# The last local transformer in 21 steps, each feed-forward inside one step

**Profiler page.** The page is one execution under the profiler, slowest core; times in us unless marked ns, Lnnn a source line. Parts: engine busy times, 40 slices in busy tenths (PEclk is TensorE's granted clock), DMA queues, the critical chain, the costliest instruction groups (busy, mean ns, idle before and its releaser), DMA issues. The chain is left out here.

```text
span 3138.8 us, 44431 instructions; the slowest of 8 cores (3093.8 to 3138.8 us)
## 1 busy us (share of the span) xinstructions
PE 2537.2 (81%) x13650; PEld 1685.5 (54%) x13650; DVE 1878.7 (60%) x5131; ACT 1683.4 (54%) x4006; POOL 870.2 (28%) x850
## 2 busy tenths in 40 slices
PE   4898588864995256799999999694579999899996
PEld 1222366651223145456555556473368788778775
DVE  3884577754542999357777777413355555665564
ACT  1687376731551122167777777332256666776673
POOL 4110544411000488200000000000154545454450
PEclk6899799975775678579999999896577888988898
DMA  5110200002000022311011110100100000000000
GB/s 101 18 8 1 66 1 1 1 1 84 1 1 18 25 61 63 77 25 24 15 26 26 26 26 20 54 1 16 59 22 22 15 21 16 28 29 8 8 1 4
DMA packets 69651, 80.20 MB, mean 26 GB/s; under 512 B 8781, under 2 KB 55546, under 8 KB 68218
## 3 DMA queue, kind: packets, MB, share of 16 engines
q1 hardware_dynamic: 66570, 72.13, 9.2%
q10 hardware_dynamic: 2592, 4.72, 0.4%
q0 software_dynamic: 256, 0.52, 0.1%
HBM read 54.49 MB, written 22.74 MB: 25 GB/s over the span
## 5 line engine op out<-in xcount | busy, mean ns | idle before, releaser
L611 PE MATMUL l2a_att_ps<-l2a_att_kT,l2a_att_qT 68*128 68x512 f32 (+3 forms) x1280 | 530.7, 558 | 19.2 <-DMA l2a_att_kT<-l2a_k_node 19.2
L611 PEld LDWEIGHTS l2a_att_ps<-l2a_att_kT,l2a_att_qT 68*128 68x128 f32 x1280 | 237.6, 201 | 230.2 <-issue 205.8
L685 ACT ACTIVATE l2a_att_other<-l2a_att_ps 128x512 f32<-128x512 f32 (+1 forms) x320 | 163.7, 522 | 241.1 <-PE l2a_att_ps L611 241.1
L754 DVE TENSOR_TENSOR l2a_att_s<-l2a_att_ps,l2a_att_other 128x512 f32<-128x512 f32 (+1 forms) x320 | 186.1, 596 | 169.0 <-ACT l2a_att_other L685 169.0
L1327 DVE CUSTOM_DVE_ANT_0 l3f_layers_s<-l3f_layers_ps,l3f_layers_mask 128x160 f32<-128x160 f32 x384 | 109.1, 321 | 170.7 <-PE l3f_layers_ps L1169 161.6
L759 DVE CUSTOM_DVE_ANT_0 l2a_att_s<-l2a_att_s,mask 128x384 f32<-128x384 f32 (+2 forms) x192 | 171.4, 892 | 25.7 <-issue 0.5
L581 POOL COPY l2a_att_weight<-l2a_weight 128x12 f32<-128x12 f32 x16 | 8.4, 528 | 637.2 <-PE l2a_att_ps L642 637.0
L1118 PE MATMUL l3f_layers_ps<-l3f_layers_wqkv,l3f_layers_hT 128*128 128x512 f32 x288 | 163.5, 712 | 15.6 <-DMA l3f_layers_wqkv<-in_L_ffn_Wqkv 15.0
L1190 PE MATMUL l3f_layers_ps<-l3f_layers_v,l3f_layers_pT 128*128 128x64 f32 x768 | 153.4, 285 | 23.7 <-ACT l3f_layers_pT L1303 23.7
L1837 DVE CUSTOM_DVE_ANT_0 l0a_att_dump<-l0a_att_ps,l0a_att_bias 128x1024 f32<-128x1024 f32 x128 | 153.3, 1218 | 27.7 <-PE l0a_att_ps L1682 23.9
L1289 ACT ACTIVATE l3f_layers_s<-l3f_layers_s,l3f_layers_low 128x160 f32<-128x160 f32 x384 | 160.2, 418 | 16.4 <-DVE l3f_layers_low L1327 13.4
(11 more groups left out here) (588 smaller groups left out, 6350.7 us busy)
## 6 DMA issues: line engine op xcount, KB each, us to landing
l3f_layers_wqkv<-in_L_ffn_Wqkv SPq DMA_DIRECT2D x6, 1536.0 KB
l2a_k<-l2a_route_k_stage SPq DMA_DIRECT2D x8, 1024.0 KB, 6.5
l2a_att_kT<-l2a_k SPq DMA_DIRECT2D x16, 512.0 KB
l2a_q<-l2a_route_q_stage SPq DMA_DIRECT2D x6, 1024.0 KB
l2a_att_qT<-l2a_q SPq DMA_DIRECT2D x16, 384.0 KB
l2f_w<-in_L_ffn_W SPq DMA_DIRECT2D x2, 2048.0 KB
l3f_layers_wo<-in_L_ffn_Wo SPq DMA_DIRECT2D x6, 512.0 KB, 4.1
l0a_att_bias<-l0a_vec SPq DMA_DIRECT2D x16, 128.5 KB
```

Of the source, the lines that this page charges most:

```text
L611: mm = pe.matmul(banks[:, c, 0:w], qT[b][0:K, at:at + P], kT[b][0:K, c * L + k0:c * L + k0 + w], start=True, stop=True)
L685: act.activation(other[:, use % 2, 0:w], unit_banks(use)[:, 1, 0:w], ACT.Copy).then_inc(other_ready, 1)
L754: dve.tensor_tensor(x[:, k0:k0 + w], banks[:, 0, 0:w], other[:, use % 2, 0:w], ALU.min).then_inc(unit_read, 1)
```

**Timings so far.**

| | before |
|---|---|
| time, median of 3 (lowest to highest) | 3112.0 us (3108.5 to 3133.95) |
| profiled execution: its time, its span | 3140.79 us, 3138.8 us |
| spans of the eight cores | 3093.8 to 3138.8 us |
| mean granted clock, die 0 and die 1 | 0.856, 0.835 |

**Reference program.**

```python
def _layer(x, Wqkv, qs, ksc, Wo, g, bln, W1, b1, W2, b2):      # 6 layers
    h = shift_tokens(x)                      # second half of the features from the row before
    q, k, v = split(h @ Wqkv)                # 16 heads of 64
    q, k = l2norm(q) * qs, l2norm(k) * ksc
    q, k = rotate_by_position(q, k)
    # windows of 32 rows; a query sees keys j with i - 32 <= j <= i
    x = x + softmax(mask(8 * q @ k.T)) @ v @ Wo
    h = shift_tokens(x)
    h = layer_norm(h) * g + bln
    a, gate = split(h @ W1 + b1)
    return x + (a * gelu(gate)) @ W2 + b2
```

**Patch.** The steps come from a list (`plan`), and for each step it is said which of its parts are done: `keys` (q, k and v of the tile), `rows` (its attention and output projection) and `ffn`. Worked through by `rows_needed` for 4 tiles, 6 layers and a window of 32, the layers have 4, 4, 4, 3, 3 and 3 tiles: 21 steps, 21 with keys, 20 with rows (layer 2, tile 0 has none) and 19 with a feed-forward (layer 2, tile 0 and layer 5, tile 1 have none). So that the same tiles are left out on every core, the cores at the start of a sequence now hold their own rows in tiles 2 and 3 as well; position and mask tables are moved there on the chip, by the core's number. The waits' counts go by what has been done (`done(..., n)`).

The whole feed-forward of a tile now runs one step behind, in the step of the next tile's attention: output projection in pair 1, first transposition in pair 3, `normalise` in pair 4, second transposition in pair 5, gate and value in pair 6, down projection in pair 7. The shift of the rows ahead moves from pair 7 to behind the pairs, and all q and k projections to the very end. The closing normalisation is done for two tiles instead of four, and stored twice. The first local transformer keeps its order.

```diff
+            dve.tensor_copy(core[:], core_id[:])
+            dve.drain()
+            for b in range(BATCH):
+                dve.tensor_scalar(first_of_batch[:, b:b + 1], core[:], float(b * SHARE), None, ALU.is_equal)
+            dve.drain()
+            dve.tensor_tensor(S.at_start[:], first_of_batch[:, 0:1], first_of_batch[:, 1:2], ALU.add)
+            dve.drain()
+            dve.tensor_scalar(S.inside[:], S.at_start[:], -1.0, 1.0, ALU.mult, ALU.add)
+            for i, n in enumerate((OWN, OWN // 2)):
+                dve.tensor_scalar(S.row_shift[:, i:i + 1], S.at_start[:], float(-n), None, ALU.mult)
...
-    N = depth * TILES
+    N = len(plan)
+    step_of = {x: n for n, x in enumerate(plan)}
...
+    close = G == 8
     behind = {"q": -2, "k": -2, "v": -1, "qT": -1, "kT": -1, "oT": 1, "wo": 1, "rows": 1, "norm": 2, "gate": 2, "value": 2, "down": 2}
     q_turns, k_turns, values = ([(what, c) for c in range(NC)] for what in ("qT", "kT", "v"))
-    if G == 8:
-        ffn_at = {"norm": 1, "gate": 3, "value": 4, "rows": 5, "down": 6}
-        aux[G - 1], aux[G] = q_turns, projected[:2] + k_turns + values + projected[2:]
+    if close:
+        behind |= {what: 1 for what in ("norm", "gate", "value", "down")}
+        ffn_at = {"rows": 3, "norm": 5, "gate": 6, "value": 6, "down": G - 1}
+        aux = [[] for _ in range(G + 1)]
+        aux[0], aux[1] = [("oT", c) for c in range(NC)], [("wo", 0)]
+        aux[G - 1], aux[G] = q_turns, k_turns + values + projected
     else:
         ffn_at = {"norm": 1, "gate": 2, "value": 3, "rows": 3, "down": G}
         aux[G] = [("down", 0)] + projected + q_turns + k_turns + values
@@ -906,13 +927,27 @@
         if g < G:
             aux[g].append((what, 0))
 
+    part_of = {what: "keys" for what in ("q", "k", "v", "qT", "kT")}
+    part_of |= {what: "rows" for what in ("oT", "wo")}
+    part_of |= {what: "ffn" for what in ("rows", "norm", "gate", "value", "down")}
...
-        return 0 <= n - behind[what] < N
+        return 0 <= n - behind[what] < N and needed[part_of[what]][n - behind[what]]
...
-        return 0 <= n < N, present(n, "v"), present(n, "wo")
+        return 0 <= n < N and needed["rows"][n], present(n, "v"), present(n, "wo")
...
             def body(n):
                 pairs, prep, out = parts(n)
 
                 def shift_tokens(m):
 
-                    if m >= TILES:
-                        act.wait_ge(x_ready, m + 1 - TILES)
-                    x0 = m % TILES * P
-                    act.activation(hT[m % 2][0:64, :], S.xT[0:64, x0 + 1:x0 + 1 + P], ACT.Copy)
-                    act.activation(hT[m % 2][64:P, :], S.xT[64:P, x0:x0 + P], ACT.Copy).then_inc(hT_ready, 1)
+                    l, t = plan[m]
+                    if l:
+                        act.wait_ge(x_ready, done(ffn_before, step_of[l - 1, t] + 1))
+                    shifted(hT[m % 2], S.xT, t).then_inc(hT_ready, 1)
 
                 def shift_rows():
 
                     act.wait_ge(*is_copied(n, ("wo", 0)))
-                    x0 = (n - 1) % TILES * P
-                    act.activation(fT[0:64, :], xm[0:64, x0 + 1:x0 + 1 + P], ACT.Copy)
-                    act.activation(fT[64:P, :], xm[64:P, x0:x0 + P], ACT.Copy).then_inc(fT_ready, 1)
+                    shifted(fT, xm, plan[n - 1][1]).then_inc(fT_ready, 1)
...
-                    if present(n, "q") and g == G - 1:
+                    if present(n, "q") and g == G - 1 and not close:
                         shift_tokens(n + 2)
-                    if out and g == ffn_at["rows"]:
+                    if present(n, "rows") and g == ffn_at["rows"] - close:
                         shift_rows()
                     for it in body_items(n, g):
                         copy_out(n, it)
...
+                if present(n, "q") and close:
+                    shift_tokens(n + 2)
...
+                dve.wait_ge(consts, 32)
+                moves = ((rope_sb[:, :, EDGE:nt], rope_sb[:, :, 0:nt - EDGE]), (band_sb[:, EDGE], band_sb[:, 0]))
+                for there, at_start in moves:
+                    dve.tensor_scalar(there, there, S.inside[:, 0:1], None, ALU.mult)
+                dve.drain()
+                for there, at_start in moves:
+                    dve.scalar_tensor_tensor(out=there, in0=at_start, scalar=S.at_start[:, 0:1], in1=there, op0=ALU.mult, op1=ALU.add).then_inc(placed, 1)
...
-                ffn_steps = {1: [("norm", affine)], 4: [("value", gated)], 6: [("down", add_down)], G: [("rows", normalise)]} if G == 8 else \
+                ffn_steps = {4: [("rows", normalise)], 5: [("norm", affine)], 6: [("value", gated)], G - 1: [("down", add_down)]} if close else \
                     {1: [("norm", affine)], 3: [("value", gated)], G: [("down", add_down), ("rows", normalise)]}
...
-                    if out and g == NC + 1:
+                    if out and g == (1 if close else NC + 1):
...
+def rows_needed(nt, depth, window):
+
+    plan, keys, rows, ffn = [], [], [], []
+    least = nt * P - OWN
+    for l in reversed(range(depth)):
+        of_keys, of_rows, of_ffn = ([t for t in range(nt) if (t + 1) * P > least - back] for back in (window + 1, 1, 0))
+        plan = [(l, t) for t in of_keys] + plan
+        keys, rows, ffn = [True for t in of_keys] + keys, [t in of_rows for t in of_keys] + rows, [t in of_ffn for t in of_keys] + ffn
+        least -= window + 2
+    return plan, {"keys": keys, "rows": rows, "ffn": ffn}
...
 def local_transformer(nc, S, name, a, prefix, nt, depth, heads, window, weights, out=None):
 
     wqkv, wo, w1, w2 = (a[prefix + k] for k in weights)
+    if out is None:
+        plan = [(l, t) for l in range(depth) for t in range(nt)]
+        needed = {part: [True] * len(plan) for part in ("keys", "rows", "ffn")}
+    else:
+        plan, needed = rows_needed(nt, depth, window)
     local_transformer_phase(nc, S, f"{name}_layers", nt, depth, heads, window, wqkv, a[prefix + "q_scale"], a[prefix + "k_scale"],
-                            wo, w1, w2, a[prefix + "vecs"], a[f"rope{window}"], a[f"band{window}"])
-    finish_phase(nc, S, f"{name}_end", None, 0, None, None, out, nt, turn=out is None, out_stored=S.out_stored)
+                            wo, w1, w2, a[prefix + "vecs"], a[f"rope{window}"], a[f"band{window}"], plan, needed)
+    if out is None:
+        finish_phase(nc, S, f"{name}_end", None, 0, None, None, None, nt)
+    else:
+        output_phase(nc, S, f"{name}_end", out, nt)
...
+def output_phase(nc, S, name, out, nt):
+
+    n, first = OWN // P, nt - OWN // P
+    with ExitStack() as ctx:
+        sb, sem, ps = phase_tools(nc, ctx, name)
+        r, y = sb("r", [P, n, E]), sb("y", [P, n, E])
+        stats, mv = sb("stats", [P, n, 6]), sb("mv", [P, n, 2])
+        var, rstd, tmp = sb("var", [P, n]), sb("rstd", [P, n]), sb("tmp", [P, n])
+        turned, y_ready = sem("turned"), sem("y_ready")
+        block = ctx.enter_context(nc.Block())
+
+        @block.sync
+        def _(sp):
+            sp.wait_ge(y_ready, 1)
+            for place in range(nt // n):
+                sp.dma_start(out[place * OWN:(place + 1) * OWN, :].rearrange("(t p) d -> p t d", p=P), y[:]).then_inc(S.out_stored, 16)
+            sp.wait_ge(S.out_stored, 16 * (nt // n))
+
+        @block.tensor
+        def _(pe):
+            for j in range(n):
+                at = 1 + (first + j) * P
+                mm = pe.transpose(ps[:, 2, j * P:(j + 1) * P], S.xT[:, at:at + P], S.ident[:])
+            mm.then_inc(turned, 1)
+
+        @block.vector
+        def _(dve):
+            dve.wait_ge(turned, 1)
+            dve.tensor_tensor(r[:], ps[:, 2, 0:n * P].rearrange("p (t d) -> p t d", t=n), S.x_tok[:, first:nt, :], ALU.add)
+            dve.drain()
+            for t in range(n):
+                dve.bn_stats(stats[:, t, :], r[:, t, :])
+            dve.drain()
+            for t in range(n):
+                dve.bn_aggr(mv[:, t, :], stats[:, t, :])
+            dve.drain()
+            dve.tensor_copy(var[:], mv[:, :, 1])
+            dve.tensor_tensor(r[:], r[:], bcast(mv[:, :, 0], 2, E), ALU.subtract)
+            dve.drain()
+            rsqrt(dve, var[:], rstd[:], tmp[:], EPS)
+            dve.tensor_tensor(y[:], r[:], bcast(rstd[:], 2, E), ALU.mult).then_inc(y_ready, 1)
```

More of the change, by code:

```diff
@@ L12 @@
 I32 = mybir.dt.int32
+U32 = mybir.dt.uint32
 AX = mybir.AxisListType.X
@@ L907, in local_transformer_phase, with done, first @@
             aux[g].append((what, 0))
+    part_of = {what: "keys" for what in ("q", "k", "v", "qT", "kT")}
+    part_of |= {what: "rows" for what in ("oT", "wo")}
+    part_of |= {what: "ffn" for what in ("rows", "norm", "gate", "value", "down")}
+    keys_before, rows_before, ffn_before = ([sum(needed[part][:n]) for n in range(N + 1)] for part in ("keys", "rows", "ffn"))
+    EDGE = nt - OWN // P if not all(needed["ffn"]) else None
+    def done(before, n):
+        return before[min(max(n, 0), N)]
+    def first(m, part):
```

(66 more changed lines are left out.)

93 lines of the change are left out of this document (50 added, 43 removed).

**After the run.** The kernel now needs 1.1% more time.

| | before | changed |
|---|---|---|
| time, median (lowest to highest) | 3110.25 us (3100.49 to 3133.95) | 3141.98 us (3136.2 to 3188.25) |
| ratio, 95% interval | | 1.0106 [1.0065, 1.0148] |
| profiled execution: its time, its span | 3140.79 us, 3138.8 us | 3137.7 us, 3135.9 us |
| TensorE instructions | 13650 | 12856 |

The kernel is 1.1% slower, with 6% fewer matmuls. Executions in which the cores of one die are held at a lower clock are left out of all ratios; where a median includes one, the undisturbed times are given with it.

The account below looks back on a forecast made before the run. The prediction took TensorE's matmul queue to bound the last local transformer (busy 132.8 of 140 us). From 3112 us it took 120 saved, added 44 for waits and 2 for tables and stores: 3038 us, range 2988 to 3080.

Parts of the forecast that it names:

- 46 us coming back: Last local transformer: 44 us from waits for the moved layer norm, plus 2 us for tables by core and extra stores.
- What goes: Last local transformer: omitted whole steps, one step's attention and two feed-forwards save about 120 us in all.
- three whole steps: Last local transformer: three of 24 steps vanish at 33.2 us each, saving 100 us.
- the step without attention: Layer 2, tile 0 keeps only keys and values; of 25 us of attention, 16 saved, as GpSimd's rotation is then exposed.
- two feed-forwards: Last local transformer: two more feed-forwards are left out, saving about 5 us.
- TensorE hides 2 of the 3.7 us and waits about 2: Pairs 4 and 5: about 2 us of TensorE work precedes the layer norm wait; 2.5 us a step lost, 48 us.
- A little returns as granted clock: Last local transformer: TensorE rests more, so its granted clock rises and the 48 us loss becomes 44 us.
- The price of a step, 33.2 us: Last local transformer: additions to xm from 2347.2 to 3111.4 us, 764.2 us over 23, give 33.2 us a step.
- The counter-case: TensorE stands through 9 of 15 us of the feed-forward's chain in 19 steps: 171 us back, 3165 us; slower 0.04.

**Why the prediction was wrong.**

The forecast was 3038 us, range 2988 to 3080; measured were 3141.98 us, ratio 1.0106 [1.0065, 1.0148], slower instead of faster.

**The main cause.** The feed-forward was pulled into one step, and with it the 15 dependent VectorE instructions of its layer norm were put where nothing was left in TensorE's in-order queue to do before the transposition of their result. TensorE stood 6.7 us once a step (87.7 us in 13 steps), and the wait also drew its clock down. With the arithmetic of the layer norm cut to one instruction and all else as changed, the kernel took 3034.63 us, 107 us less. With the old order and the same number of steps it took 3001.49 us, some 141 us less (143 us from the first to the last addition to xm, the attention's sum). So the order cost about 141 us, 107 of them through the layer norm's arithmetic, and this was more than the 102 to 114 us that the omitted steps brought. The forecast had 46 us coming back.

**What goes: near in sum, wrong in one term.** The forecast was 120 us: 100 for three whole steps, 16 for the step without attention, 5 for two feed-forwards. In the old order this amount of work less made the kernel 0.9634 of before [0.9588, 0.9681], 114 us; from the first to the last addition to xm, on cores whose clock did not stay at 0.81, it was 101.5 us less (622.0 against 723.5). Three steps of 32 us are 96 of these. The step without attention was worth about 1 us there and not 16: with a step on either side it took 94.4 us, where the same three took 95.7 us with all their parts. In the changed kernel the three took 101.3 us against 121.5 for three ordinary ones, so there it saved 20 us, but from a step that had become longer. The two feed-forwards were not measured alone. That the sum came near is partly luck.

**TensorE hides 2 of the 3.7 us and waits about 2: wrong, and this is the step that failed.** The forecast took the length of the arithmetic from a step in which it ran free, 3.7 us, and credited TensorE with about 2 us of products and scores in front of the wait, so that it would wait about 2 us. The 2 us of work were there (2698.0 to 2700.05 us), but TensorE had finished them before the arithmetic began at 2700.36: its rows had been ready since 2696.6 us, and VectorE's queue first held the last steps of q's and k's norms, the minima and a copy. So nothing covered the arithmetic, and the wait was 6.1 us in this step and 6.7 on average. And the arithmetic took 5.4 to 7.1 us in an ordinary step instead of 3.7, because GpSimd was turning k by position at that moment. One instruction on 128x1 numbers lasted 1.78 us instead of 0.16 and ended with GpSimd's. With GpSimd held back until the layer norm was done, the arithmetic took 3.8 to 4.1 us, TensorE's wait fell to 4.7 us a step and the ratio from 1.0106 to 0.9995, about 35 us. (The kernel before had this too: in its timeline on core 5 the arithmetic took 5.7 us in five of the 24 steps, where nobody waited for it.) The Trainium skill, SBUF — State Buffer, section Summary: rules for kernel authors, says that of a VectorE instruction with two SBUF inputs and a GpSimd instruction that reads SBUF the second one fully blocks until the first is through. The trace agrees: GpSimd's had begun at 2701.77 us and VectorE's at 2701.91, and they ended 0.02 us apart.

**A little returns as granted clock: wrong in sign.** The forecast let 4 of 48 us return because TensorE rests more. TensorE stood from 2700.1 to 2706.2 us; the clock fell from 1.00 to 0.50 (2.4 to 1.2 GHz) at 2704.1 us and came back only at 2710.9 us. Over the whole block (2340 to 3100 us) the granted clock was 0.96 on the six cores without long stretches at 0.81 in the kernel before, and 0.88 on every core of the changed one. In one step of 202 matmuls TensorE was busy 31.08 us, against 28.24 us in the old order at clock 1.00: 2.8 us lost to the clock beside 5.2 us to idling. The forecast had 2.5 us for both, the runs 8.1. The Trainium skill, TensorE: Matmul & The Clock Gate, section HAM oscillation — how this bites in real kernels, describes this pattern, a pause in every round that makes each round begin at the lower clock; this trace agrees, once a step, with VectorE's chain as the pause.

**The price of a step, 33.2 us: a mixed number.** It was read on a core that ran at 0.81 for long and included the short last steps. On a core without such stretches the ordinary steps were 31.5 to 33.4 us apart. For the saving this error is small, 4 us in three steps. But it hides a part of the loss: against such a core the new order costs 8 us a step, where core 5, with 34.8 us in most of its steps before, shows 6.

**The counter-case** in the forecast was nearer: TensorE standing through 9 us of the feed-forward's chain in each step, 171 us back, 3165 us. Slower by over 1% was given 0.04. The runs gave 8.1 us a step and 141 us back, but not by standing along the whole chain: it was one long wait, for the layer norm, and the clock behind it.

What stays open: the 33 us between the kernel with the one-instruction layer norm and the old order (41 by their ratios) were not taken apart. Its step still shows a wait of 2.3 us at the same place and a granted clock of 0.95.

**What to carry to other kernels.**

Before a chain that crosses engines is shortened in distance, add up its serial length and ask what the in-order queue of the busiest engine holds in front of each of its waits; work counts as cover only if it is still undone when the chain starts. In this kernel, starting the layer norm one pair sooner, or keeping GpSimd's long instructions out of it, brought back about 50 and 35 us without leaving anything more out. The first stopped short because TensorE now waited 2.0 us a step for a copy that had come to stand behind the norms in VectorE's queue. Taking a wait away does not test a chain: with the wait alone removed it moved to the next matmul (84.3 us in 14 steps, ratio 1.001), and only the removal of the arithmetic behind it showed the cause.

**What the runs showed of the hardware that was not expected.**

The granted clock was neither 1.00 nor 0.50 but 0.81 on cores 4 and 5 of the kernel before, on core 5 for 90 us without a break (2580 to 2670 us), while the six others had 0.98 or 0.99 in the same part (2420 to 2560 us of each core's span: 0.83 on cores 4 and 5). In the changed kernel, whose TensorE rests once a step, no core's mean in 2420 to 2560 or 2560 to 2700 us was below 0.87; that the rest is the reason is not shown. The Trainium skill, TensorE: Matmul & The Clock Gate, section Seeing it yourself, describes a limit of 13/16 under dense matmuls that takes a whole die; the value agrees (0.81), but here two cores of the die had it and two did not.

Small dependent VectorE instructions, 0.16 us each by their spans, follow each other every 0.235 us (2753.24, 2753.48, 2753.71 us in the timeline with the layer norm one pair sooner), so the 15 instructions of a layer norm take 3.75 to 3.8 us in series, of which a share of busy time shows only a part.
